# The cross-attention mask as one VectorE instruction instead of two GpSimd passes, with new engine orders and two kinds of loads issued by ScalarE

**Trace summary.** How to read it: one execution, slowest core, us unless ns; L and a number is a source line. 1 busy time by engine, 2 the same in 40 slices (tenths; PEclk the granted TensorE clock), 3 DMA queues, 4 the chain that set the end, 5 groups by cost and what they waited for, 6 DMA issues and landing times. The chain is left out here.

```text
span 1829.8 us, 37449 instructions
## 1 busy us (share of the span) xinstructions
PE 1771.0 (97%) x12163; PEld 1453.5 (79%) x12163; DVE 1378.3 (75%) x4919; ACT 1109.0 (61%) x3292; POOL 1332.0 (73%) x1117
## 2 busy tenths in 40 slices
PE   6899999999999999999999999999999999998878
PEld 4778788888888888888888888888888888887656
DVE  2323788878777787877778787787877778889993
ACT  1245767566666666666666666656675665667542
POOL 0244899878777787877778787777878777887881
PEclk9999999999999999999999999999999999999899
DMA  8310000000000100000010000000000000000000
GB/s 275 107 38 6 14 7 19 7 15 16 15 22 7 30 7 16 16 16 22 7 30 4 15 19 16 21 7 25 9 16 19 15 22 7 19 7 19 7 13 15
DMA packets 38919, 44.19 MB, mean 24 GB/s; under 512 B 4854, under 2 KB 35350, under 8 KB 38214
## 3 DMA queue, kind: packets, MB, share of 16 engines
q1 hardware_dynamic: 38726, 41.79, 7.7%
HBM read 37.48 MB, written 4.29 MB: 23 GB/s over the span
## 5 line engine op out<-in xcount | busy, mean ns | idle before, releaser
L716 POOL TENSOR_SCALAR work<-work 128x512 f32<-128x512 f32 x256 | 388.2, 1516 | 143.2 <-DVE work L1208 140.9
L1258 PE MATMUL bank<-work,w 128*128 128x256 f32 x1792 | 405.7, 379 | 0.0
L1258 PEld LDWEIGHTS bank<-work,w 128*128 128x128 f32 x1792 | 333.9, 190 | 43.2 <-issue 1.5
L720 POOL TENSOR_TENSOR work<-work 128x512 f32<-128x512 f32 x256 | 327.1, 1278 | 26.1 <-ACT work L942 5.0
L1258 PE MATMUL bank<-work 128*32 128x128 f32 (+5 forms) x4308 | 292.7, 347 | 7.6 <-ACT work L942 3.2
L942 ACT ACTIVATE work<-bank,nmc 128x256 f32<-128x256 f32 x512 | 218.8, 491 | 88.1 <-DVE work L1201 62.1
L1258 PE MATMUL bank<-work,wm 128*128 128x256 f32 x1072 | 252.7, 381 | 1.8 <-ACT work L882 1.3
L1429 PEld LDWEIGHTS bank<-ident,work 128*128 128x128 f32 x1536 | 180.0, 142 | 77.0 <-issue 38.9
L1429 PE MATMUL bank<-ident,work 128*128 128x128 f32 x1536 | 229.2, 277 | 11.6 <-POOL work L720 5.8
L1193 DVE MAX8 work<-bank 128x8 f32<-128x256 f32 x512 | 191.4, 415 | 61.7 <-PE bank L1258 61.6
L1258 PEld LDWEIGHTS bank<-work 128*32 128x32 f32 (+2 forms) x4308 | 175.9, 132 | 69.5 <-issue 53.7
(11 more groups left out here) (164 smaller groups left out, 2841.2 us busy)
## 6 DMA issues: line engine op xcount, KB each, us to landing
bias_row<-gate_rows SPq DMA_DIRECT2D x48, 128.0 KB, 3.0
gate_row<-gate_rows SPq DMA_DIRECT2D x48, 128.0 KB, 3.0
ctx_in<-in_ctx_dram SPq DMA_DIRECT2D x16, 256.0 KB, 3.7
work<-in_L_xcond_e_w_dram SPq DMA_DIRECT2D x6, 512.0 KB, 6.1
w<-in_L_xcond_e_w_dram SPq DMA_DIRECT2D x6, 512.0 KB, 7.7
work<-in_L_xcond_w_ada_dram SPq DMA_DIRECT2D x1, 2304.0 KB, 8.3
res<-in_x_dram SPq DMA_DIRECT2D x16, 128.0 KB, 2.1
res<-in_x_dram SPq DMA_DIRECT2D x32, 64.0 KB, 2.5
```

What stands on the lines that cost most here:

```text
L716: g.tensor_scalar(s2[:, k % 2, :], s2[:, k % 2, :], 0.5 * REPLACED, None, ALU.is_le).then_inc(mask_ready.sem, 1)
L720: g.tensor_tensor(e, e, s2[:, k % 2, :], ALU.mult).then_inc(p2_ready.sem, 1)
L1258: return nc.tensor.matmul(out_, lhsT, rhs, start=(k == 0), stop=(k == n - 1))
```

**Old kernel.**

| | before |
|---|---|
| time, median of 3 (us) | 1830.46 |
| profiled execution's own time (us) | 1831.86 |
| its span (us) | 1829.8 |
| mean granted TensorE clock | 0.994 |
| TensorE busy (us, share) | 1771.0, 97% |
| VectorE busy | 1378.3, 75% |
| ScalarE busy | 1109.0, 61% |
| GpSimd busy | 1332.0, 73% |
| bytes moved by DMA | 44.19 MB |

**Task.**

```python
def _topk_cross_attn(h, ctx, w_q, b_q, w_kv, b_kv, w_co, b_co):
    q = (h @ w_q + b_q).reshape(B, L, H, D)              # B, L, H, D = 16, 256, 16, 16
    kv = (ctx @ w_kv + b_kv).reshape(B, Lc, 2, H, D)
    k, v = (kv[:, :, 0], kv[:, :, 1])
    scores = jnp.einsum('bqhd,bkhd->bhqk', q, k) / jnp.sqrt(jnp.float32(D))
    top_s, top_i = jax.lax.top_k(scores, TOPK)           # TOPK = 16 of Lc = 256
    attn = jax.nn.softmax(top_s, axis=-1)
    v_bh = jnp.transpose(v, (0, 2, 1, 3))
    vg = jnp.take_along_axis(v_bh[:, :, None, :, :], top_i[..., None], axis=3)
    o = jnp.einsum('bhqk,bhqkd->bqhd', attn, vg).reshape(B, L, C)
    return o @ w_co + b_co
```

**Patch.** The mask step moves from GpSimd to VectorE: one scalar-tensor-tensor compares the scores with half the sentinel and multiplies the 0/1 result with the exponentials. All five engines' repeated orders are new, the opening lists now cover the first batches in full, and closing lists for the last batches exist. ScalarE issues the loads of the small vectors (fewer and longer ones) and of the context, SyncE keeps the rest, and the loads of `w_m1` and `w_m2` come from SyncE's plan. The gate rows pass through another buffer.

```diff
@@ orders (each engine's list is replaced; of VectorE's and GpSimd's, in part)
 DVE_ORDER = [
-    "r2b_3@-1 top1@0 M5@-2",
-    "top2@0 m1_0@1 pr@2 M6@-2",
+    "top0@0 mk15@-1 M2@-2",
+    "top1@0 v1@1 r2b_3@-1 m1_0@1 lg@2",
+    "mk0@0 top2@0 m1_1@1 mk1@0 M3@-2",
...
 POOL_ORDER = [
-    "mk4@0 nrm3@-1 rp2_0@0",
-    "mk5@0 H3@2 mk6@0",
-    "rp1_0@1",
+    "H2@2 H3@2",
+    "rp1_0@1",
...
-PE_CLOSING = []
+PE_CLOSING = [
+    "ctxT@13 M6@8 M7@8 T2_2@10 H6@12 T1_2@11 S2_3@10 S1_2@11 T2_3@10 co@9 H4@12 T1_3@11",
...
+    "PV2_2@15 T2_13@15 M2@14 T2_14@15 M3@14 M4@14 M5@14 T2_15@15 M6@14 PV2_3@15 M7@14 co@15",
+    "ym0@14 ym1@14 hT3@15 M0@15 M1@15 M2@15 M3@15 M4@15 M5@15 M6@15 M7@15 ym0@15",
+    "ym1@15",
+]
@@ GpSimd
-                if name[0:2] == "mk":
-
-                    pool.wait_ge(top.sem, top.at(b, 9 * k + 9))
-                    g.tensor_scalar(s2[:, k % 2, :], s2[:, k % 2, :], 0.5 * REPLACED, None, ALU.is_le).then_inc(mask_ready.sem, 1)
-                    pool.wait_ge(mask_ready.sem, mask_ready.at(b, k + 1))
-                    pool.wait_ge(exp2_ready.sem, exp2_ready.at(b, 2 * k + 2))
-                    e = es2[:, (CROSS_GROUPS * b + k) % 3, :]
-                    g.tensor_tensor(e, e, s2[:, k % 2, :], ALU.mult).then_inc(p2_ready.sem, 1)
@@ VectorE
+                if name[0:2] == "mk":
+                    g = int(name[2:])
+                    dve.wait_ge(top.sem, top.at(b, 9 * g + 9))
+                    dve.wait_ge(exp2_ready.sem, exp2_ready.at(b, 2 * g + 2))
+                    e = es2[:, (CROSS_GROUPS * b + g) % 3, :]
+                    v.scalar_tensor_tensor(e, s2[:, g % 2, :], 0.5 * REPLACED, e, ALU.is_le, ALU.mult).then_inc(p2_ready.sem, 1)
@@ loads
-        mrow = wm2[:, 4:6, :]
+        mrow = w_gated
...
-        vectors = [ln_gamma, ln_beta, b_qkv[0:C], b_qkv[C:2 * C], b_q, b_kv[0:C], b_m1]
-        vectors += [e_b1[e] for e in range(E)] + [gate_b1]
-        vectors += [b_ada[3 * s * C:(3 * s + 2) * C] for s in range(3)]
-        vectors += [e_b2[e] for e in range(E)] + [b_qkv[2 * C:3 * C], b_kv[C:2 * C]]
+        vectors = [ln_gamma, ln_beta, b_m1, b_q, b_qkv, b_kv, e_b1.rearrange("e r -> (e r)"), gate_b1, b_ada,
+                   e_b2.rearrange("e c -> (e c)"), cond_1024.rearrange("b c -> (b c)")]
...
         LOADS = [
-            (vectors_loaded, vector_loads),
             (query_key_loaded, [(raw_q, rows(Wq)), (raw_k, rows(Wk))]),
-            ("x", 0), ("ctx", 0),
+            ("x", 0),
...
-            (wm1_loaded, [(wm1[:, :, :], rows(w_m1))]),
             ("rows", 0),
-            (wm2_loaded, [(wm2[:, :, :], rows(w_m2))]),
...
             for name, b in walk(SP_PLAN):
+                if name == "mlp":
+                    sp.wait_ge(setup_mm, max(written(n)[1] for n in SETUP if n[0:5] == "w_w2_" or n == "w_wqk"))
+                    sp.dma_start(wm1[:, :, :], rows(w_m1)).then_inc(wm1_loaded, 16)
+                    sp.dma_start(wm2[:, :, :], rows(w_m2)).then_inc(wm2_loaded, 16)
...
-                if name == "ctx" and b >= 2:
-                    load_ctx(b)
@@ ScalarE
+            def load_ctx(b):
+                act.dma_start(ctx_in[:, :, :], ctx_1024[b, :, :].rearrange("(t p) c -> p t c", p=P)).then_inc(ctx_loaded.sem, 16)
+
+            for dst, src in vector_loads:
+                act.dma_start(dst, src).then_inc(vectors_loaded, 16)
+            load_ctx(0)
...
                 if name == "evT":
                     read_by(COMBINED, b - 1)
                     copied(name, b, evT[:, :, :], evT_ready)
+                    if b + 1 < B:
+                        load_ctx(b + 1)
```

More of the change, by code:

```diff
@@ L32 @@
 PE_ORDER = [
[L33 to L48, removed]
+    "k1@1 T2_13@-1 M2@-2 T2_14@-1 H0@2 v1@1 T2_15@-1",
+    "lg@2 S2_1@0 S1_0@1 M3@-2 H1@2 H2@2",
+    "T1_0@1 T2_0@0 v2@0 PV2_3@-1 H3@2 M4@-2 ctxT@3 S2_2@0 S1_1@1",
+    "Y0@2 T1_1@1 T2_1@0 M5@-2",
+    "M6@-2 M7@-2 T2_2@0 H6@2 T1_2@1",
+    "S2_3@0 S1_2@1 T2_3@0 co@-1 H4@2",
+    "T1_3@1 T2_4@0 PV2_0@0 Y1@2 T2_5@0 S2_4@0 S1_3@1",
+    "T1_4@1 T1_5@1 PV1_0@1 ym0@-2 H5@2 ym1@-2",
@@ L49 @@
+    "T1_6@1 T2_6@0 g@2",
+    "T1_7@1 S2_5@0",
+    "S2_6@0 T2_7@0 PV1_1@1 kp@3",
+    "hT3@-1 so@1 Y2@2 nxT@3 T2_8@0 PV2_1@0 T2_9@0",
+    "M0@-1 M1@-1 sc@3 hT2@1 S2_7@0 T2_10@0",
+    "q2@1 T2_11@0 PT@3",
+    "k2@1 hT1@2 evT@3 q1@2 T2_12@0 PV2_2@0",
+    "S2_0@1 lgT@3",
 ]
 ACT_ORDER = [
[L51 to L66, removed]
+    "R2_2@-1 lgT@2 t2_12@-1 k1@1 t2_13@-1",
@@ new lines @@
+    "M2@-2 e2_0@0 t2_14@-1",
+    "e2_1@0 H0@2 x16_3@-1 t2_15@-1 e1_0@1",
+    "H1@2 M3@-2 e2_2@0 H2@2 lg@2 t1_0@1 e1_1@1 e2_3@0 R2_3@-1",
+    "t2_0@0 M4@-2 H3@2 ctxT@3 e1_2@1 t1_1@1 M5@-2",
+    "t2_1@0 e2_4@0 M6@-2 e1_3@1",
+    "e2_5@0 t2_2@0 M7@-2 H6@2 x16_0@0 t2_3@0 e1_4@1 t1_2@1 e2_6@0",
+    "H4@2 e1_5@1 t2_4@0 e2_7@0 R2_0@0 t1_3@1",
+    "x16_1@0 t2_5@0 e1_6@1 t1_4@1 t1_5@1",
+    "e2_8@0 R1_0@1",
+    "e1_7@1 H5@2 e2_9@0 t1_6@1",
+    "t2_6@0 t1_7@1 t2_7@0 R1_1@1 g@2 hT3@-1 e2_10@0",
@@ L67 @@
+    "kp@3 nxT@3 R2_1@0 t2_8@0 e2_11@0 M0@-1",
+    "e2_12@0 M1@-1 t2_9@0 hT2@1 sc@3 t2_10@0 x16_2@0 q2@1 PT@3",
+    "t2_11@0 e2_13@0 hT1@2",
+    "k2@1 e2_14@0 evT@3 q1@2 e2_15@0",
 ]
 DVE_ORDER = [
-    "M4@-2 top0@0 lg@2",
-    "r2b_3@-1 top1@0 M5@-2",
-    "top2@0 m1_0@1 pr@2 M6@-2",
[L72 to L84, removed]
+    "top0@0 mk15@-1 M2@-2",
+    "top1@0 v1@1 r2b_3@-1 m1_0@1 lg@2",
+    "mk0@0 top2@0 m1_1@1 mk1@0 M3@-2",
+    "top3@0 mk2@0 v2@0 pr@2 O2_3@-1 mix@2 M4@-2 m1_2@1",
+    "top4@0 Y0@2 mk3@0 m1_3@1 M5@-2",
+    "r2a_0@0 top5@0 r1_0@1 mk4@0 M6@-2 M7@-2 mk5@0 m1_4@1",
@@ L85 @@
+    "top6@0 m1_5@1 co@-1 r2b_0@0",
+    "top7@0 st3@-1 mk6@0 r2a_1@0 Y1@2 O2_0@0 mk7@0 m1_6@1",
+    "m1_7@1 top8@0 mk8@0 O1_0@1 ym0@-2",
+    "r2b_1@0 top9@0 ym1@-2 zg@2 r1_1@1 mk9@0",
+    "top10@0 O1_1@1 st0@3",
+    "top11@0 so@1 mk10@0 st2@1 Y2@2",
+    "top12@0 O2_1@0 x1@2 r2a_2@0 M0@-1 M1@-1 nm@3",
+    "st1@2 mk11@0 p0@3 top13@0 mk12@0",
+    "r2b_2@0 top14@0 mk13@0",
+    "top15@0 O2_2@0 r2a_3@0 mk14@0",
 ]
 POOL_ORDER = [
-    "mk4@0 nrm3@-1 rp2_0@0",
-    "mk5@0 H3@2 mk6@0",
+    "H2@2 H3@2",
@@ L89 @@
     "rp1_0@1",
[L90 to L102, removed]
+    "",
+    "",
+    "rp2_0@0",
+    "H6@2 nrm3@-1",
+    "H4@2 gw1@1 rp1_1@1",
+    "H5@2 nrm0@3",
+    "rp2_1@0",
+    "",
+    "nrm2@1 nrm1@2 rp2_2@0",
+    "",
+    "H0@3",
+    "",
+    "gw2@0 H1@3",
@@ L103 @@
+    "rp2_3@0",
 ]
 SP_ORDER = [
-    "ctx@3 gate2@0",
-    "bias2@1",
     "",
@@ L110 @@
     "",
-    "",
-    "gate3@-1 store@-2 x@3",
-    "bias1@2",
-    "bias3@0",
-    "",
-    "",
-    "gate1@2",
-    "",
+    "bias2@3",
+    "gate2@2",
+    "x@5",
+    "gate3@1",
+    "store@0",
+    "bias1@4",
+    "",
+    "bias3@2",
+    "",
+    "gate1@4",
     "",
@@ L122 @@
 PE_OPENING = [
[5 rows of a table removed]
[38 rows of a table added]
 ]
 ACT_OPENING = [
-    "w_tq w_tk ctxT@0 w_tanh w_wqk nxT@0 w_tv kp@0 sc@0 PT@0",
-    "evT@0 H0@0 w_tw2_0 w_tw2_1 H1@0 w_tw2_2 w_tw2_3 w_tw2_4 w_tw2_5 lgT@0",
-    "H2@0",
[37 rows of a table added]
 ]
 DVE_OPENING = [
[3 rows of a table removed]
-    "w_gate2 w_ada w_adat w_gate w_free",
[34 rows of a table added]
 ]
 POOL_OPENING = [
-    "nrm0@0 H0@0 H1@0 H2@0 H3@0 w_gaps",
-]
-SP_OPENING = []
-PE_CLOSING = []
[L145 to L148, removed]
[7 rows of a table added]
+]
+SP_OPENING = [
[6 rows of a table added]
+]
+PE_CLOSING = [
[36 rows of a table added]
+]
+ACT_CLOSING = [
[39 rows of a table added]
+]
+DVE_CLOSING = [
[34 rows of a table added]
+]
+POOL_CLOSING = [
[7 rows of a table added]
+]
+SP_CLOSING = [
[5 rows of a table added]
+]
 FIRST, LAST = -6, B + 6
@@ L228, in build @@
         wm2 = sb("wm2", [P, HID // P, C])
-        vecs = sb("vecs", [P, 28])
-        gamma, beta, bq1, bk1, bq2, bk2 = [vecs[:, 2 * n:2 * n + 2] for n in range(6)]
-        bm1 = vecs[:, 12:28]
+        vecs = sb("vecs", [P, 32])
+        gamma, beta, bm1, bq2 = vecs[:, 0:2], vecs[:, 2:4], vecs[:, 4:20], vecs[:, 20:22]
+        bq1, bk1, bv1, bk2, bv2 = [vecs[:, 2 * n:2 * n + 2] for n in range(11, 16)]
         gate_b2_all = sb("gate_b2_all", [P, 1, C])
@@ L410, in build @@
         exp2_ready = signal("cross_exp_ready", 2 * CROSS_GROUPS)
-        mask_ready = signal("cross_mask_ready", CROSS_GROUPS)
         p2_ready = signal("cross_weights_ready", CROSS_GROUPS)
@@ L501, in build @@
         vec_rows = raw(P)
-        vecs_raw = raw(68)
+        vecs_raw = raw(70)
         cond_tanh = raw(B, NC)
@@ L505, in build @@
         rout_b = raw(1)
-        hid_b, ada_b = vecs_raw[:, 0:14], vecs_raw[:, 14:26]
-        eb2_col, bv_col = vecs_raw[:, 26:32], vecs_raw[:, 32:36]
-        cond_bc = vecs_raw[:, 36:68].rearrange("p (b c) -> p b c", b=B)
+        hid_b, ada_b, eb2_col = vecs_raw[:, 0:14], vecs_raw[:, 14:32], vecs_raw[:, 32:38]
+        cond_bc = vecs_raw[:, 38:70].rearrange("p (b c) -> p b c", b=B)
         raw_q, raw_k = wm1[:, :, 6 * C:7 * C], wm1[:, :, 7 * C:8 * C]
@@ L532, in build @@
             at += n
```

(29 more changed lines are left out.)

**Outcome.** The kernel now needs 1.4% more time.

The kernel after takes 1857.82 us (median, 1856.12 to 1859.97), the kernel before beside it 1830.63 us: a ratio of 1.0141, 95% interval 1.0128 to 1.0154. It is 27 us slower, where 10 us less were forecast, and lies outside the range of 1804 to 1838 us.

A forecast was written before the change was run, and what follows sets the result against it. TensorE was taken to bound the middle, VectorE the drain. The terms -6 (opening) + 5 (drain masks) - 5.8 (mask waits) - 3 (closing order) gave -10 us, from 1830 to 1820 us, range 1804 to 1838.

The forecast's parts named there:

- The middle costs nothing: Middle, 1000 to 1400 us: VectorE rises from 78% to about 89% busy, still under TensorE; no change in time.
- The opening gives 6 us: Start: ScalarE issues the small vectors, heavy weights start at once, shortening TensorE's first wait of 8.7 us; 6 us off.
- The masks add 5 us in the drain: Drain, VectorE the limit: last batch's masks add 11.1 us, the new closing order hides about half; 5 us on.
- TensorE's 5.8 us of waits for GpSimd's mask go: TensorE's waits for the GpSimd mask disappear once VectorE does the mask; 5.8 us off.
- The closing order saves 3 us: End of the run: a closing order that spreads the last batches saves a further 3 us, an estimate.
- the strongest case against: Middle: TensorE loses 1 us a batch, 16 us; drain: full 11 us shown; 1845 us. Chance of slower: 0.24.
- the 0.69 us of the forecast: Each of 256 masks on VectorE: costed at 692 ns, from its own scalar-tensor-tensor of the same 128x512 shape; 177 us.

**Why the prediction was wrong.**

The kernel became 27 us slower (1830.6 to 1857.8 us), and all of it comes in the drain, the end of the run in which no new batch starts: after the top-16 search of batch 13 begins. The main cause is that VectorE, which already limited the last three batches, got the masks on top of its work there, and that the new orders (with the moved loads) use it less well there than the old ones did. From the first top-16 step of batch 13 to the end, in one trace each:

| masks of the last three batches | old orders and loads | new orders and loads |
|---|---|---|
| none | 278.2 | 294.8 |
| two GpSimd passes | 278.8 | 328.4 |
| one VectorE instruction | 300.1 | 307.6 |

(In the 328.4 us VectorE waits for GpSimd's masks, 115.7 us over the whole run; the new orders are not made for them.) Without any mask the new orders cost 16.6 us, and the masks on VectorE add 12.8 us to that. The two are not independent: taken the other way round, the masks cost 21.9 us with the old orders, and the new orders add 7.5 us. With the new orders the masks make VectorE busy 26.0 us longer up to the last top-16 step (212.7 to 238.7 us), and 12.4 us of that fill time in which it was idle (29.2 to 16.8 us). Against the 28.8 us in all stands the lead of 3.5 us with which the new kernel reaches batch 13. Point by point:

- **The middle costs nothing.** The forecast had VectorE at 89% of the middle, under TensorE. Measured: 354 of 400 us, 88.5%, and TensorE busy 399.2 of 400 us. With the masks of batches 7 to 9 cut to 8 columns the time stayed at 1856.6 us. The 89% was right in part by luck: a mask took 0.88 us in the middle and not 0.69, some 11 us more in 400, and four kinds of VectorE's other instructions became shorter by some 10 us in 400 (a 128x256 tensor-scalar went from 1.02 to 0.35 us on average). The reason was too short as well: with the mask alone moved and the old orders kept, the kernel lost 30 us before batch 13. A share under 100% is not slack enough when an engine runs a fixed list.
- **The opening gives 6 us.** It gave 4.6 us in the first 100 us (TensorE idle 19.7 us before, 15.1 after), and 3.5 us were left at batch 13. The new kernel has more to do from there, 1785 matmuls instead of 1756, some 4.6 us by my estimate from the old rate (279 us for 1756), so even that lead may be work put off. The mechanism was off too: the first wait of TensorE did not go but grew, 8.7 us for the vectors to 12.0 us for the context, which ScalarE issues behind the vectors.
- **The masks add 5 us in the drain.** This term was mis-sized. It took the 16 masks of the last batch and let the order hide half. The stretch in which VectorE is the limit holds far more: 41 masks run after 1600 us, 28.0 us of VectorE. With the new orders, leaving out the masks of the last three batches gains 12.8 us from batch 13 on. With the old ones, where masks on VectorE make it busy 239.6 of 248.5 us, they cost 21.3 us more than GpSimd's.
- **TensorE's 5.8 us of waits for GpSimd's mask go.** They were worth nothing that shows. With no mask in the last three batches the kernel before took 1831.7 us, a ratio of 0.9996 [0.9987, 1.0006]. My reading is that VectorE's top-16 work ended last behind those waits: it was busy 19.8 of 20 us in two windows there.
- **The closing order saves 3 us.** This is the step that failed most: a guess that rested on no row. Without masks in the last three batches the new orders cost 16.6 us in the drain. The 29 matmuls put off are some 4.6 us of it by the estimate above; the rest goes with VectorE's idle time, 29.2 against 20.4 us, mostly waits for ScalarE.

What was forecast as the strongest case against, VectorE too slow in middle and drain, had the right engine and the wrong place: it put 16 us into the middle, where none came with the new orders, and knew nothing of what the orders cost in the drain.

How the 16.6 us divide between the closing lists, the opening lists, the repeated order and the moved loads stays open; no kernel with one of them alone changed was run. No wait in that stretch is put down to a DMA, with new or old orders. Which stage of the last batches should be moved was not tried either.

**What to carry to other kernels.**

Size a change by the stretch in which its engine is the limit, and count every instance that falls there: here, with the new orders, VectorE had slack in the middle (354 of 400 us busy) and little after batch 13 began (238.7 of 255.5 us), and of the masks' 215 us of VectorE time 28 us fell after 1600 us. Leaving out the masks of the last three batches gained 12.8 us. A milestone that each batch has once, such as the first instruction of a stage, shows in one table where two kernels part; totals do not. A new order of an in-order engine is a change of its own: with the masks on VectorE, the new orders and loads won 34 us up to batch 13 (1581.4 to 1547.5 us) and lost 7.5 us after it. Price it by taking out the work it was made for, with both orders, and do not expect the two prices to add up the same way in either sequence.

**What the runs showed of the hardware.**

The mask instruction reads two tensors of 128x512 from SBUF and takes 0.68 us when no GpSimd instruction overlaps it (118 of 256, 0.65 to 0.69 us). Beside GpSimd's tensor-tensors of the same size it took up to 1.76 us. In all 60 cases where such a GpSimd instruction was already running, the mask ended 0.54 to 0.58 us after that instruction's end, with 0.10 to 1.22 us of it left. The timeline after, at 699 us (start, duration):

```profile
699.43 1.27 POOL L978 TENSOR_TENSOR work<-work 128x512 f32<-128x512 f32 x1
...
700.09 1.16 DVE L1437 SCALAR_TENSOR_TENSOR work<-work 128x512 f32<-128x512 f32 x1
...
700.66 1.72 POOL L967 TENSOR_TENSOR w_gated<-wco,gate_row 128x512 f32<-128x512 f32 x1
```

The mask starts 0.61 us before GpSimd's instruction ends at 700.70 and ends 0.55 us after it; the next GpSimd instruction, which starts beside the mask, takes 1.72 us against a mean of 1.30 to 1.34 us for the two 128x512 tensor-tensors of the hidden layer. The Trainium skill, page "SBUF — State Buffer", section on who interferes with whom, says that VectorE and GpSimd share one pair of ports and that an instruction of VectorE with two SBUF inputs and a GpSimd instruction reading SBUF lock each other out for a whole instruction, the first to start winning. The trace agrees for GpSimd's tensor-tensors of 128x512. It does not for GpSimd's tensor-scalar of the norms where that came first: 14 of 16 masks that started beside a running one took 0.68 to 0.69 us, with up to 0.82 us of it left, the other two 0.72 and 0.93 us. Where the mask came first, the tensor-scalar took 1.23 to 1.90 us against a median of 1.22 (6 cases). The effect made the masks 0.88 us long in the middle instead of the 0.69 us of the forecast, and with those of three batches cut short the time did not move; after 1600 us, where GpSimd is busy 48 of 255 us, they took 0.68 us.
